# Attention and quantised feed-forward layer: the first weight's loads on ScalarE's queue, half its absolute sums on VectorE, and a new order for the first five tiles

## The edit

Four things. The first weight's four loads are issued by ScalarE instead of SyncE. VectorE takes the absolute sums of its first two quarters (`weights_first`, a reduction with absolute value), ScalarE keeps the other two. The matmul that adds the sums over the partitions writes the last column of `bank_a` instead of `pv`, and takes its turn among the users of that bank; with that the first `values` no longer waits for the second weight's factor. And `SHIFT` and `WEIGHTS` give nearly every step of tiles 0 to 4 and of the weights a new position. Shifts of up to three units are left out of the diff below, except in `maxima` and `max_read`.

```diff
--- before.py
+++ after.py
@@ -105,18 +105,80 @@
-SHIFT = {}
+SHIFT = {
+    'stack_ql': {0: [-61], 1: [-32], 2: [-25], 3: [9]},
+    'stack_qh': {0: [-56], 1: [-30], 2: [-32], 3: [8], 4: [15]},
+    'stack_kh': {0: [-71], 1: [-47], 2: [-29], 3: [-1], 4: [7]},
+    'load_v': {0: [-29], 1: [-9], 2: [-12], 3: [-2], 4: [1]},
+    'store': {0: [9], 1: [-2], 2: [9], 3: [-3], 4: [-11]},
+    'stack_kl': {0: [-71], 1: [-38], 2: [-37], 3: [8], 4: [1]},
+    'xr': {0: [-17], 1: [4], 2: [3], 3: [-9], 4: [8]},
+    'crow': {0: [-36], 1: [-33], 3: [9], 4: [-3]},
+    'load': {0: [-112], 1: [-64], 2: [-64], 3: [-53], 4: [-41]},
+    'rstd2': {0: [-7], 2: [-2], 3: [-2]},
...
+    'xn': {0: [-26], 1: [-25], 2: [-27], 3: [-28], 4: [-12]},
+    'ql': {0: [-32], 1: [-29], 2: [-21], 3: [-19], 4: [12]},
+    'finish': {0: [-6], 1: [-7], 2: [-10], 3: [-1], 4: [-1]},
+    'xn2': {0: [-6], 2: [1], 3: [-1]},
+    'sums': {0: [-35, -29, -27, -23, -21, -24, -22, -20], 1: [-14, -10, -7, -1, -1, -4, -2, -2], 2: [-6, -4, -1, -3, -2, -5, -2, -3], 3: [-4, 0, 1, -1, -1, -2, 1, 0], 4: [-4, -1, 1, -2, -1, -4, -4, -4]},
+    'rstd': {0: [-23], 1: [-30], 2: [-21], 3: [-29], 4: [-7]},
+    'residual': {0: [-11], 1: [1], 2: [-1], 4: [1]},
+    'hidden_quantise': {0: [-2, -1], 1: [0, 1], 2: [0, 1], 3: [-4, -4]},
+    'key_rsqrt': {0: [-41], 1: [-35], 2: [-34], 3: [-46], 4: [-16]},
+    'kl': {0: [-54], 1: [-52], 2: [-9], 3: [-15], 4: [-12]},
+    'key_scale': {0: [-54], 1: [-55], 2: [-30], 3: [-28], 4: [-12]},
+    'attend': {0: [-6]},
...
+    'key_scale_b': {0: [-67], 1: [-72], 2: [-48], 3: [-37], 4: [-10]},
...
+    'moments2': {0: [-4], 1: [-1], 2: [-1], 3: [-1]},
+    'stats_x': {0: [-38], 1: [-52], 2: [-66], 3: [-43], 4: [-13]},
+    'norm2': {0: [-5], 1: [-1], 2: [-1], 3: [-1]},
+    'norm2b': {0: [-4], 1: [-1], 2: [-1], 3: [-1]},
+    'ct_low': {0: [-12], 1: [-5], 2: [1], 3: [1]},
+    'max_read': {0: [-49, -39, -36, -36, -30, -28, -27, -29, -30, -31, -27, -26, -25, -28, -22, -22], 1: [-18, -13, -12, -13, -12, -11, -10, -9, -11, -14, -15, -14, -13, -16, -16, -15], 2: [-10, -5, -4, -5, -3, -3, -3, -4, -6, -9, -5, -5, -5, -4, -3, -3], 3: [-4, 0, 0, -1, -1, 1, 4, 3, 2, -1, -2, -1, 0, -3, -1, -1], 4: [-2, 0, 0, -1, -1, 0, 1, 3, 2, -1, 0, 0, 0, -1, -1, 0]},
...
+    'invert': {0: [-8], 2: [-1]},
+    'aggregate': {0: [-37], 1: [-47], 2: [-32], 3: [-22], 4: [-5]},
...
+    'invert_b': {0: [-7], 2: [-1]},
+    'invert_c': {0: [-6]},
+    'moments': {0: [-31], 1: [-37], 2: [-14], 3: [-11], 4: [1]},
...
+    'kh': {0: [-36], 1: [-42], 2: [-35], 3: [-46], 4: [-7]},
+    'qh': {0: [-22], 1: [-28], 2: [-24], 3: [1], 4: [10]},
...
+    'ct_evac': {0: [-32], 2: [2], 3: [1]},
+    'key_squares': {0: [-34], 1: [-44], 2: [-41], 3: [-43], 4: [-26]},
...
+    'maxima': {0: [-69, -61, -53, -53, -44, -36, -38, -31, -23, -23, -25, -25, -24, -10, -4, -4], 1: [-5, -5, -3, -4, -2, -2, -4, 1, 2, 1, 1, 1, 0, 1, -1, 0], 2: [0, 1, 2, 1, 2, 2, 1, 2, 2, 0, -1, 1, 1, 3, 2, 2], 3: [0, 0, -1, 0, 2, 3, 2, 2, 5, 4, 0, 0, 1, 1, 0, 0], 4: [-2, -1, -1, -1, 0, 0, -1, 0, 0, 1, 0, 0, 0, 1, -1, 1]},
...
+    'ct': {0: [-6], 2: [1], 3: [1]},
...
+    'values': {0: [-8, 2, 2, 1], 1: [-10, -8, -1, 2], 2: [-2, -2, -1, 0], 3: [-1, -1, 0, 0], 4: [-1, -1, 0, 0]},
+    'key_norm': {0: [-48], 1: [-62], 2: [-36], 3: [-16], 4: [-3]},
...
+}
 WEIGHTS = dict(
-    load=[-55, -42, -4, 2, -28, -20, -6, -1],
-    rows=[-79, -47, -30, 10],
-    abs=[-76, -72, -42, -40, -12, -5, 7, 14],
-    sum=[-27, 20],
-    sum_pe=[-45, 15],
-    quantise=[-32, -17, -17, -15, 20, 20, 20, 26],
-    convert=[-29, -21, -7, -2, 15, 16, 22, 32],
+    load=[-94, -93, -90, -82, -47, -2, 7, 7],
+    rows=[-93, -83, -73, -22],
+    abs=[-83, -76, -68, -60, -1, 4, 15, 15],
+    sum=[-59, 14],
+    sum_pe=[-91, 17],
+    quantise=[-57, -53, -51, -51, 15, 15, 18, 29],
+    convert=[-50, -47, -46, -44, 19, 21, 25, 33],
 )
@@ -349,6 +411,7 @@
         y_done = sem("y_done")
         w_loaded = [[sem(f"w_loaded{k}{q}") for q in range(NC)] for k in range(2)]
         w_abs = sem("w_abs")
+        w_first = sem("w_first")
         w_step = sem("w_step")
         WS = 4
         w_quant = [sem(f"w_quant{k}") for k in range(2)]
@@ -417,12 +480,6 @@
                 k = slot.ring(off) % 2
                 wait(sp, y_done, slot, 1, off, 1)
                 sp.dma_start(o_t[slot.at(1, off, 0), :, :], ys[:, k, :]).then_inc(y_stored[k], 16)
-            def weights_load(k, q):
-                part = slice(q * F, (q + 1) * F)
-                sp.dma_start(wraw[:, part], w1t_in[:, part]).then_inc(w_loaded[k][q], 16)
-            weights = [(WEIGHTS["load"][q], weights_load, 0, q) for q in range(NC)]
             def run(slot):
                 steps = {"load": load, "load_v": load_values, "stack_qh": stack_qh, "stack_kh": stack_kh, "stack_ql": stack_ql,
@@ -431,9 +488,6 @@
                     for name in ORDER["sp"]:
                         for off, number in due(slot, u, name):
                             steps[name](slot, off, *number)
-                    for at, step, *which in weights:
-                        if at == UNITS * slot.b + u:
-                            step(*which)
             for r in range(2):
@@ -446,15 +500,17 @@
                 sp.wait_ge(y_stored[r], 16 * (TILES // 2 + 1))
-        def users(*steps):
+        def users(*steps, sums=False):
             order = sorted((position(step, n, t), ORDER["pe"].index(step), -t, n, step, done, per_tile * t + m)
                            for step, n, done, per_tile, m in steps for t in range(TILES))
+            if sums:
+                order = sorted(order + [(WEIGHTS["sum_pe"][k], len(ORDER["pe"]), 0, k, "weights_sum", w_step, WS * k + 2) for k in range(2)])
             return {(step, n, -t): (before[5], before[6]) for before, (_, _, t, n, step, _, _) in zip(order, order[1:])}
         BANK_A = users(("key_norm", 0, key_clamped, 1, 1), ("ht", 0, ht_evac, 2, 1), ("ht", 1, ht_evac, 2, 2),
                        ("ct", 0, ct_low, 1, 1), ("xqt", 0, xqt_evac, 1, 1),
-                       ("first", 1, gate_done, FC, 2), ("first", 3, gate_done, FC, 4))
+                       ("first", 1, gate_done, FC, 2), ("first", 3, gate_done, FC, 4), sums=True)
         BANK_B = users(("denominators", 0, dn_spread, 1, 1), ("first", 0, gate_done, FC, 1), ("first", 2, gate_done, FC, 3),
                        ("second", 0, y_scaled, 1, 1))
@@ -654,14 +710,17 @@
             def weights_load(k, q):
                 part = slice(q * F, (q + 1) * F)
-                act.wait_ge(w_conv, q + 1)
-                act.dma_start(wraw[:, part], w2t_in[:, part]).then_inc(w_loaded[k][q], 16)
+                if k == 1:
+                    act.wait_ge(w_conv, q + 1)
+                act.dma_start(wraw[:, part], (w1t_in, w2t_in)[k][:, part]).then_inc(w_loaded[k][q], 16)
             def weights_abs(k, q):
                 act.wait_ge(w_loaded[k][q], 16)
-                if q + k:
-                    act.wait_ge(w_abs, NC * k + q)
+                if k:
+                    act.wait_ge(w_abs, NC // 2 + q)
+                elif q > NC // 2:
+                    act.wait_ge(w_abs, q - NC // 2)
                 act.activation(w2t[:, 0:NC, :], wraw[:, q * F:(q + 1) * F].rearrange("p (c d) -> p c d", d=D), ACT.Abs,
                                accum_out=wst[:, k, q:q + 1]).then_inc(w_abs, 1)
@@ -672,8 +731,8 @@
                 dst = w1t[:, q:q + 1, :].rearrange("p c f -> p (c f)") if k == 0 else w2t[:, NC * q:NC * (q + 1), :].rearrange("p g d -> p (g d)")
                 act.activation(dst, wraw[:, q * F:(q + 1) * F], ACT.Sign, bias=magic[:, :]).then_inc(w_conv, 1)
-            weights = ([(WEIGHTS["load"][NC + q], weights_load, 1, q) for q in range(NC)] +
-                       [(WEIGHTS["abs"][NC * k + q], weights_abs, k, q) for k in range(2) for q in range(NC)] +
+            weights = ([(WEIGHTS["load"][NC * k + q], weights_load, k, q) for k in range(2) for q in range(NC)] +
+                       [(WEIGHTS["abs"][NC * k + q], weights_abs, k, q) for k in range(2) for q in range((1 - k) * NC // 2, NC)] +
                        [(WEIGHTS["convert"][NC * k + q], weights_convert, k, q) for k in range(2) for q in range(NC)])
             def run(slot):
@@ -838,13 +897,20 @@
                 dve.tensor_scalar(sm[:, QS:QS + 1], sm[:, HR:HR + 1], LEVELS, hz, ALU.mult, ALU.mult).then_inc(hidden_factor, 1)
                 dve.tensor_scalar(sm[:, FO:FO + 1], sm[:, HS:HS + 1], wst[:, 1, 8:9], None, ALU.mult).then_inc(out_factor, 1)
+            def weights_first(k, q):
+                dve.wait_ge(w_loaded[k][q], 16)
+                dve.tensor_reduce(out=wst[:, k, q:q + 1], in_=wraw[:, q * F:(q + 1) * F], axis=AX.X, op=ALU.add,
+                                  apply_absolute_value=True).then_inc(w_first, 1)
             def weights_scale(k):
                 w = wst[:, k, :]
-                dve.wait_ge(w_abs, NC * (k + 1))
+                dve.wait_ge(w_abs, NC // 2 + NC * k)
+                if k == 0:
```

(58 more changed lines are left out.)

## The program it belongs to

```python
def attention(q, k, v):                     # 8 heads, split along the 256 rows: 32 rows a head
    qk = einsum('bdm,bdn->bmn', qh, kh) / sqrt(32)
    return einsum('bmn,bcn->bcm', softmax(qk), vh)

def act_quant(x):                           # a factor for each token
    scale = 127.0 / clip(max(abs(x), axis=-1), 1e-5)
    return clip(round(x * scale), -128, 127) / scale

def weight_quant(w):                        # one factor for the whole matrix
    scale = 1.0 / clip(mean(abs(w)), 1e-5)
    return clip(round(w * scale), -1, 1) / scale

bitlinear = lambda x, w: einsum('bsd,fd->bsf', act_quant(x), weight_quant(w))
x = x + attention(layernorm(x), ctx, ctx)
x = x + bitlinear(silu(bitlinear(layernorm(x), W1)), W2)
```

## The kernel as it stood

| | |
|---|---|
| time, median of 3 runs | 768.25 us (767.36 to 768.55) |
| the profiled execution | 768.11 us, span of its core 766.3 us |
| TensorE busy | 712.4 us (93%) |
| VectorE busy | 687.8 us (90%) |
| ScalarE busy | 623.2 us (81%) |
| GpSimd busy | 620.6 us (81%) |
| DMA | 76.66 MB moved, 100 GB/s mean |

### Its profile

The page is one execution under the profiler, slowest core; times in us unless marked ns, Lnnn a source line. Parts: engine busy times, 40 slices in busy tenths (PEclk is TensorE's granted clock), DMA queues, the critical chain, the costliest instruction groups (busy, mean ns, idle before and its releaser), DMA issues.

```text
span 766.3 us, 13862 instructions
## 1 busy us (share of the span) xinstructions
PE 712.4 (93%) x4324; PEld 287.0 (37%) x4324; DVE 687.8 (90%) x1584; ACT 623.2 (81%) x1017; POOL 620.6 (81%) x624
## 2 busy tenths in 40 slices
PE   0479899999999999999999999999999999999984
PEld 0122344444433444444444444444444434443321
DVE  2778999999999999999999999999999999997552
ACT  4677798888888898888888889888888888888832
POOL 2754788888988898888989889888898988877742
PEclk9996899999999999999999999999999999999998
DMA  8873323334433443323443334332244422211000
GB/s 305 232 231 97 97 75 71 91 86 110 111 112 111 112 104 89 78 82 92 111 111 111 112 111 103 84 80 84 96 110 112 111 83 84 70 42 43 15 15 27
DMA packets 53960, 76.66 MB, mean 100 GB/s; under 512 B 7808, under 2 KB 32384, under 8 KB 52864
## 3 DMA queue, kind: packets, MB, share of 16 engines
q1 hardware_dynamic: 53312, 71.59, 33.6%
q10 hardware_dynamic: 576, 4.19, 1.6%
HBM read 41.94 MB, written 8.39 MB: 66 GB/s over the span
## 4 chain that ended last, share of the span: by engine, by line
PE 85%; DVE 4%; ACT 3%; POOL 3%; issue 2%; DMA 1%; SPq 0%; POOLq 0%; ACTq 0%
PE pv L923 15%; PE st L900 15%; PE mxp L910 14%; PE bank_b L954 13%; PE bank_b L932 8%; PE bank_a L983 7%; PE bank_b L983 7%; PE bank_a L942 4%; DVE mx L738 2%; DMA late<-w 1%; POOL sums L513 1%; PE bank_a L960 1%; PE bank_a L971 1%; ACT probs L589 1%; ACT w1t L673 1%
## 5 line engine op out<-in xcount | busy, mean ns | idle before, releaser
L589 ACT ACTIVATE probs<-st,sm 128x512 f32<-128x512 f32 x512 | 330.4, 688 | 32.7 <-PE pv L923 18.1
L513 POOL TENSOR_TENSOR sums<-probs 128x512 f32<-128x512 f32 x256 | 331.9, 1321 | 5.6 <-ACT probs L589 5.6
L738 DVE TENSOR_REDUCE mx<-mxp 128x1 f32<-128x512 f32 x512 | 326.0, 677 | 3.3 <-PE mxp L910 2.9
L900 PE MATMUL st<-qs,ks 98*128 98x512 f16 x512 | 193.0, 390 | 4.0 <-ACT probs L589 3.9
L910 PE MATMUL mxp<-ks,qs 96*128 96x512 f16 x512 | 167.0, 401 | 7.2 <-DVE mx L738 5.0
L954 PE MATMUL bank_b<-w2t,late 128*128 128x512 f16 x512 | 132.6, 383 | 0.0
L923 PE MATMUL pv<-probs,vt 128*32 128x512 f32 x1024 | 130.7, 606 | 0.0
L900 PEld LDWEIGHTS st<-qs,ks 98*128 98x128 f16 x512 | 53.0, 103 | 103.6 <-issue 50.3
L625 ACT ACTIVATE late<-late,sm 128x512 f32<-128x512 f32 x64 | 45.6, 716 | 50.3 <-DVE sm L838 50.3
L547 POOL TENSOR_SCALAR late<-late,sm 128x512 f32<-128x512 f32 x64 | 43.7, 696 | 49.7 <-DVE sm L838 49.7
L812 DVE TENSOR_REDUCE hmx<-late 128x1 f32<-128x512 f32 x128 | 81.4, 677 | 0.0
(11 more groups left out here) (78 smaller groups left out, 878.3 us busy)
## 6 DMA issues: line engine op xcount, KB each, us to landing
cs<-ctx SPq DMA_DIRECT2D x32, 256.0 KB, 3.4
xs<-x SPq DMA_DIRECT2D x32, 256.0 KB, 4.2
qs<-qh SPq DMA_DIRECT2D x64, 128.0 KB, 3.6
ks<-kh SPq DMA_DIRECT2D x64, 128.0 KB, 3.6
vt<-values_t SPq DMA_DIRECT2D x32, 256.0 KB, 3.4
xr<-x SPq DMA_DIRECT2D x32, 256.0 KB, 3.6
out<-late SPq DMA_DIRECT2D x32, 256.0 KB, 3.3
late<-w SPq DMA_DIRECT2D x4, 1024.0 KB, 11.2
```

The lines of the kernel that those rows point to most:

```text
L513: pool.tensor_tensor(sums[:, pair, h, :], probs[:, 2 * pair, h, :], probs[:, 2 * pair + 1, h, :], ALU.add).then_inc(sum_done, 1)
L589: act.activation(probs[:, c, h, :], st[slot.at(UNITS, 0, u) % STB][:, :], ACT.Exp, scale=sm1[:, r, ESC:ESC + 1]).then_inc(exp_done, 1)
L738: dve.reduce_max(mx[:, slot.ring(off), NC * h + c:NC * h + c + 1], mxp[slot.at(UNITS, off, m) % MXB][:, :], axis=AX.X).then_inc(max_done, 1)
L900: pe.matmul(st[slot.at(UNITS, 0, u) % STB][:, :], ks[0:3 * DH + 2, r, h, c * P:(c + 1) * P], qs[0:3 * DH + 2, r, h, :], start=True, stop=T ...
```

## Measured

The edit hardly moved the run time (-0.25%).

| | before | after |
|---|---|---|
| time, median | 767.49 us (765.51 to 768.91, 20 runs) | 765.24 us (763.12 to 767.69, 20 runs) |
| ratio, 95% interval | | 0.9975 (0.9965 to 0.9984) |
| profiled execution, span | 768.11 us, 766.3 us | 765.23 us, 763.4 us |
| first maximum starts, in the profile | 26.02 us | 25.50 us |
| first score starts, in the profile | 46.20 us | 45.24 us |

What follows compares the result with a forecast made beforehand. TensorE was taken as the limit from about 90 to 720 us, VectorE close behind; the gain lay in the head. First scores 10 us earlier, 1.29 us set against new waits: about 10 us off 768.25, 758.2 us, range 752.5 to 763.5.

Steps and rivals of the forecast that it cites:

- The squares move ahead of the weight's sums: Head, ScalarE: the first keys, squared at 16.27 us after two absolute sums of the weight, are squared first instead.
- Everything of the first two tiles is stacked by about 14 us: Head: squaring first lets everything for the first two tiles be stacked by about 14 us; first maxima came at 26.02 before.
- The weight has landed at some 16 us, the sum follows, the other maxima start near 19 us: Head, new gate: 4 MB of weight plus 1 MB of x and ctx land, then are summed; other maxima 7 us earlier.
- VectorE's sums cost 2.2 to 2.7 us each, mostly in idle time: Head, VectorE: two absolute sums, each four times a 512-column reduction of 677 ns at most, mostly inside its idle time.
- Some 3 us less in the first tile's other maxima: Head: the first tiles' kl, statistics and row fills move ahead of the gate, taking about 3 us more out of the maxima.
- First scores near 36 us: End of the head, TensorE: first scores near 36 us instead of 46.20, 10 us earlier.
- No more comes after the first scores than one wait of 1.29 us: First scored tile: TensorE no longer waits 1.29 us for the second weight before its values; denser queues and possible new waits offset.
- The even middle is hardly touched: From about 90 to 720 us, where TensorE is the limit, the change hardly touches the kernel.
- The stated slower outcome: New orders starve TensorE later, the 0.64 granted clock returns in full tiles, VectorE cannot catch up: 771 us; slower 0.04.

## Looking back

### Why the prediction was wrong

It forecast 758.2 us, 752.5 to 763.5, with the sign right and the size wrong: about 10 us expected, 2.25 us measured (765.24 against 767.49 us, ratio 0.9975, interval 0.9965 to 0.9984). That the sign came out right is in part luck. The forecast had the whole gain ahead of the first score; there the three profiles with this head stand 1.0 us ahead of the one profile of the kernel before, 0.8 us behind it and 1.3 us behind it. Most of the gain arises behind the first score.

**Main cause: the transfers of the head, not ScalarE's order, time the first maxima.** From 5 to 25 us the DMA engines are busy for 88% of the time in the changed kernel (86% before). The change moves 4 MB of weight loads to a second queue, where they run beside tile 2's x and the copies that stack the first tiles' rows (SBUF to SBUF, 128 KB each), and these transfers get only a small part of the DMA engines. In the changed kernel it is tile 2's x that is held: it takes 11.85 us to land (4.60 us when the weight loads waited for it), and VectorE's order puts the statistics of it ahead of what the first queries need. With the change the first query rows land at 25.4 us and the first maximum starts at 25.50 us, 0.5 us earlier than before (26.02); in two other profiles with the same head it started at 27.3 and 27.6 us. With three of the four 1 MB loads left out and nothing else changed, the first maximum starts at 19.27 us and the kernel takes 758.71 us instead of 767.13 before it (ratio 0.9898). This run removes both effects of those bytes, the slower small transfers and the late landing of the weight, and does not price them apart. It also bounds the cause: of the 11 us by which the first queries were stacked later than forecast (25.4 instead of 14), some 6 go with those loads, and the other 5 stay, as the queries still land only at 19.1 us. The view of the DMA queues of the changed kernel, 10 to 15 us (queue: packets, MB, share of the 16 engines; q10 carries the weights, q1 the rest):

```profile
q10 hardware_dynamic: 217, 1.61, 82.9%
q1 hardware_dynamic: 211, 0.32, 19.5%
```

The two queues pass nearly the same number of packets, and those of the weights are five times as large. The Trainium skill, page DMA: Bandwidth & Descriptors, section Queues, rings and completion order, says that each DMA engine goes round its queues packet by packet. By that rule small packets get few bytes, and the trace agrees: 217 packets against 211, 1.61 MB against 0.32. One trace shows more than the rule: with the weight loads issued from 8.8 us on, the first keys' copies, issued at 11.62 us, moved no packet before 15.5 us, while the weights kept the DMA engines busy. What held them is open; from 20 to 22 us both queues passed 68 packets, 0.56 and 0.07 MB.

Step by step:

- *The squares move ahead of the weight's sums.* Right: 3.96 us instead of 16.27.
- *Everything of the first two tiles is stacked by about 14 us.* This is the step that failed. It put in nothing for the weight loads that now run beside tile 2's x and beside these copies, nor for VectorE's new order, which waits for that x. The first tile's queries were stacked at 25.4 us, and the second tile's copies were only issued from 24.27 us on. The visible culprit, VectorE's 6.82 us wait for tile 2's x, is not the cause by itself: with those statistics placed later the queries were normalised 5.6 us earlier, the last of their copies took 8.98 us instead of 3.03, and the kernel took 764.76 us (ratio 0.9973), as the change does.
- *The weight has landed at some 16 us, the sum follows, the other maxima start near 19 us.* Missed by 8 us. Even in the kernel before, the loads issued between 3.5 and 5.9 us took up to 14.7 us each. The forecast's 5 MB at 305 GB/s left out that the stacking and tile 2's x and ctx share the DMA engines (by 25.5 us the changed kernel had moved 6.87 MB, at a mean of 269 GB/s), and that ScalarE issues the fourth load at 6.72 us, behind its waits for the first keys. In the kernel with the statistics placed later, the last quarter landed at about 23.7 us; in the change ScalarE sums it from 23.73 to 25.6 us. So this gate stood right behind the first: had the queries been stacked earlier, all maxima but the first would have waited for the sum.
- *VectorE's sums cost 2.2 to 2.7 us each, mostly in idle time.* The size is right (2.29 us). The place is not: they ran from 18.79 to 23.5 us, after the long wait. With one load left they were on the path, from 15.28 us to the sum's matmul at 22.95.
- *Some 3 us less in the first tile's other maxima.* About right: from the second maximum on (27.50 us) to the first score TensorE and VectorE took 17.7 us, where 17 was forecast; in the kernel before it was 20.2 us, from 26.02 us on.
- *First scores near 36 us.* They came at 45.24 us in the profile of the change, 1 us gained instead of 10.
- *No more comes after the first scores than one wait of 1.29 us.* Too low, the other way: the lead (by how much an operation starts earlier than in the kernel before) grows from 1 us at the first score to 5 us at tile 2, and by 3.3 to 4.4 us in all seven profiled kernels with the new order. The 1.29 us were TensorE's idle time before the matmul of the second weight's sum. The first values stood behind that matmul in TensorE's order and started at 66.80 us; with the change they go ahead of it and start at 54.42 us, which the forecast did not count. The granted clock was 1.00 from 60 to 75 us (the level of 2.4 GHz), where it had been 0.64. How much of the growth is the values' earlier start, how much the clock and how much the rest of the order was not tried.
- *The even middle is hardly touched.* It took back 2.1 us. From tile 4 to tile 6 the lead falls from 4.96 to 2.88 us, while kl (VectorE's rounding remainder of the keys) of tiles 8 and 9 takes 1.88 us instead of 0.74 beside GpSimd's additions. In the five traces in which kl of these tiles keeps its place in the order, each kl held that long goes with 1.0 to 1.1 us of lead lost between tile 4 and tile 6: two with 2.1 us in two kernels, one with 1.1 us in three. That is agreement in every case, not a proof: two attempts to take the collision away failed. One unit later the additions still held kl (1.81 us; 767.28 us in all). One unit earlier kl took 0.73 us, but GpSimd's quantisation took 1.24 us instead of 0.69 and the kernel 779.01 us, so that this stretch pays when GpSimd is held, too. Against the rival, that VectorE's work as such takes the lead back, stand the kernels with three of the four loads left out: they kept 7.5 and 8.0 us of lead to the end.

The Trainium skill, page SBUF — State Buffer, section SBUF: two separate sides, describes one pair of ports shared by VectorE and GpSimd and held for a whole instruction, also when a VectorE operation with two SBUF inputs meets a GpSimd operation that reads SBUF. The traces agree: kl has two such inputs, and either it (1.88 instead of 0.74 us) or GpSimd's operation (1.24 instead of 0.69 us) waits.

The stated slower outcome, a low granted clock in full tiles, did not occur: from 75 us to 740 us the granted clock read 1.00.

### What to carry to other kernels

Before crediting an earlier start, list the bytes that have to move before the first product, and which of them come in small packets: here a bulk load on a second queue overtook the small transfers that the critical chain needed, and a wait that is taken away in an engine's order is then spent in a copy (3.03 us became 8.98 us). A long landing time in the chain of waits is a reason to ask what else the queues carry, before the order is blamed. And where two engines are both busy for 98% or more of a tile, an earlier start shifts their phase; look for an operation whose duration changes in the middle (0.74 to 1.88 us), as what was won in the head can be paid back there.

### What the hardware showed

- Two queues with work shared the DMA engines by packets, not by bytes: 217 and 211 packets but 1.61 and 0.32 MB in 5 us. Alone in the same stretch, all transfers being in one queue, the kernel before moved 2.13 MB.
- The last copy of a tile's queries, 128 KB from SBUF to SBUF, took 3.03 us with the weights nearly done, and 8.98 us when it was issued at 16.64 us: for some 3 us beside the weights, then behind the copies that these had held up in its own queue (413 packets of it and 6 of the weights from 20 to 22 us).
- An operation of VectorE with two SBUF inputs that met operations of GpSimd was lengthened from 0.74 to 1.88 us, or lengthened the other from 0.69 to 1.24 us. Started 0.05 us ahead of GpSimd's quantisation, kl was not held; started about 0.1 us before the end of one addition that was followed at once by another, it was held through both.
